# First attention: the loop over the first three groups of heads written out on four engines

### What is the reference?

```python
# x: (4, 256, 512), ctx: (4, 64, 512); 32 query heads in 4 groups of 8, head size 128
h = concat([ctx, layernorm(x)], axis=1)                 # 320 keys for each batch
q = (layernorm(x) @ Wq).reshape(b, 256, 4, 8, 128)
k = (h @ Wk).reshape(b, 320, 4, 128)
v = (h @ Wv).reshape(b, 320, 4, 128)
attn = softmax(einsum('bqhgd,bkhd->bhgqk', q, k) / sqrt(128))
x = x + tanh(g_xattn[0]) * (einsum('bhgqk,bkhd->bqhgd', attn, v) @ Wo)
# then: feed-forward (1376 wide), a second attention (32 heads, 8 groups, 64 keys), feed-forward (1792 wide)
```

### What was edited?

The `Fori` of the first attention is replaced by a Python loop on the four engines, so that the three passes are written out as instructions, with g a constant in each. Nothing is reordered, added to or taken from the work of an engine.

```diff
@@ pe_attn0
-            with pe.Fori(0, KV0 - 1) as g:
+            for g in range(KV0 - 1):
                 for i in range(UNITS0):
                     pe_unit0(pe, g, i, False)
@@ ac_attn0
-            with ac.Fori(0, KV0 - 1) as g:
+            for g in range(KV0 - 1):
@@ ve_attn0
-            with ve.Fori(0, KV0 - 1) as g:
+            for g in range(KV0 - 1):
@@ po_attn0
-            with po.Fori(0, KV0 - 1) as g:
+            for g in range(KV0 - 1):
```

### Where does the old version spend its time?

How to read it: one execution, slowest core, us unless ns; L and a number is a source line. 1 busy time by engine, 2 the same in 40 slices (tenths; PEclk the granted TensorE clock), 3 DMA queues, 4 the chain that set the end, 5 groups by cost and what they waited for, 6 DMA issues and landing times.

```text
span 1655.0 us, 25129 instructions
## 1 busy us (share of the span) xinstructions
PE 1584.6 (96%) x8824; PEld 1350.6 (82%) x8824; DVE 1112.0 (67%) x1882; ACT 794.0 (48%) x1578; POOL 449.5 (27%) x313
## 2 busy tenths in 40 slices
PE   6999999999999999998999998999999999989998
PEld 5788878888788888886787887898898888877887
DVE  5677667766677667778515247888888888884232
ACT  3455444545455445554433334555554554535443
POOL 3021111211121111111344443544544454420000
PEclk8999999999999999999999997999999999999999
DMA  6000100000000000000233331111111110002232
GB/s 186 1 27 26 39 28 27 27 27 26 15 26 26 27 26 26 20 14 7 77 95 96 108 96 39 51 38 38 51 38 38 51 51 19 16 10 61 67 76 82
DMA packets 102481, 74.46 MB, mean 45 GB/s; under 512 B 33904, under 2 KB 89200, under 8 KB 102384
## 3 DMA queue, kind: packets, MB, share of 16 engines
q1 hardware_dynamic: 102384, 73.23, 15.1%
HBM read 71.12 MB, written 2.10 MB: 44 GB/s over the span
## 4 chain that ended last, share of the span: by engine, by line
PE 48%; issue 29%; DVE 12%; POOL 8%; ACT 2%; DMA 0%; DVEq 0%; POOLq 0%; SPq 0%; ACTq 0%
PE bank_a L440 11%; PE bank_s L440 7%; PE bank_t L979 5%; PE bank_o L440 5%; PE bank_s L482 3%; PE bank_b L535 3%; PE bank_t L535 3%; PE bank_t L508 2%; POOL q_rms L1624 2%; POOL wq_lo L883 2%; DVE vw_lo L1520 2%; PE bank_b L979 1%; PE bank_t L1228 1%; DVE q1T_lo L1468 1%; DVE x_sb L1526 1%
## 5 line engine op out<-in xcount | busy, mean ns | idle before, releaser
L902 POOL TENSOR_TENSOR prob<-prob,ones 128x256 f32<-128x256 f32 x64 | 39.3, 615 | 624.7 <-ACT prob L670 624.7
L670 ACT ACTIVATE prob<-bank_s,nmax 128x320 f32<-128x320 f32 x256 | 133.1, 525 | 127.8 <-DVE nmax L783 127.8
L440 PE MATMUL bank_a<-xT_hi,wq_hi 128*128 128x512 f32 (+1 forms) x512 | 180.8, 353 | 1.1 <-DVE qT_lo L793 1.1
L440 PE MATMUL bank_a<-xT_hi,wq_lo 128*128 128x512 f32 (+1 forms) x512 | 174.4, 341 | 0.0
L440 PE MATMUL bank_a<-xT_lo,wq_hi 128*128 128x512 f32 (+1 forms) x512 | 173.8, 339 | 0.0
L716 ACT ACTIVATE pT_hi<-bank_t 128x512 fp32r<-128x512 f32 x192 | 108.2, 597 | 117.9 <-PE bank_t L508 113.0
L783 DVE TENSOR_REDUCE nmax<-bank_s 128x1 f32<-128x320 f32 x256 | 115.7, 486 | 32.1 <-PE bank_s L482 32.1
L508 PE MATMUL bank_t<-ident,prob 128*128 128x128 f32 x768 | 106.9, 276 | 12.6 <-DVE pT_hi L821 6.8
L508 PEld LDWEIGHTS bank_t<-ident,prob 128*128 128x128 f32 x768 | 91.3, 141 | 33.4 <-DVE pT_hi L821 10.7
L811 DVE SCALAR_TENSOR_TENSOR x_sb<-bank_b,gain,x_sb 128x512 f32<-128x512 f32 x128 | 95.2, 744 | 20.4 <-PE bank_b L535 20.4
L440 PEld LDWEIGHTS bank_a<-xT_hi,wq_lo 128*128 128x128 f32 x512 | 96.9, 189 | 12.1
(11 more groups left out here) (238 smaller groups left out, 4765.9 us busy)
## 6 DMA issues: line engine op xcount, KB each, us to landing
stage<-in_wq SPq DMA_DIRECT2D x16, 512.0 KB, 3.7
stage<-in_wo SPq DMA_DIRECT2D x16, 512.0 KB, 3.3
stage<-in_wq1T SPq DMA_DIRECT2D x16, 512.0 KB, 3.6
stage<-in_wo1T SPq DMA_DIRECT2D x16, 512.0 KB, 3.6
stage<-in_wg0T SPq DMA_DIRECT2D x22, 256.0 KB, 2.9
stage<-in_wu0T SPq DMA_DIRECT2D x22, 256.0 KB, 3.3
stage<-in_wd0T SPq DMA_DIRECT2D x22, 256.0 KB, 3.4
stage<-in_wg1T SPq DMA_DIRECT2D x28, 128.0 KB, 2.3
```

The source lines that it names most:

```text
L440: mm = pe.matmul(out_ap, a(c), b(c), start=first and c == chunks[0] and n == 0, stop=last and c == chunks[-1] and n == len(passes) - 1)
L670: ac.activation(prob[:, i % 2, j, 0:KVL0], bank_s[j % 2][:, 0:KVL0], ACT.Exp, bias=nmax[:, j:j + 1], accum_out=rsum[:, i % 2, j:j + 1]).th ...
```

### How long did it take before?

| | |
|---|---|
| time, median of 3 runs | 1655.86 us |
| the profiled execution: its own time | 1656.82 us |
| the profiled execution: span | 1655.0 us |
| PE busy | 1584.6 us (96%) |
| DVE busy | 1112.0 us (67%) |
| ACT busy | 794.0 us (48%) |
| POOL busy | 449.5 us (27%) |
| core's mean granted clock | 0.986 |

### Did it help?

Run time stayed within half a per cent, down by 0.29%.

| | before | after |
|---|---|---|
| time, median (20 runs each, on the same chips) | 1653.51 us | 1649.39 us |
| lowest to highest | 1649.99 to 1657.88 us | 1646.47 to 1650.97 us |
| ratio after / before, 95% interval | | 0.9971 (0.9964 to 0.9978) |
| the profiled execution: its own time / span | 1656.82 / 1655.0 us | 1647.45 / 1645.6 us |

The kernel is faster by 0.29%, 4.8 us by the ratio (0.0029 x 1653.5) and 4.1 us by the medians. The forecast of 1649.2 us lies beside the measured 1649.39 us, but the saving does not: 6.7 us were forecast. The base of the sum, 1655.86 us, was the median of three runs and 2.3 us above that of twenty, and this covered the difference. The forecast gave 0.68 to faster by over 0.3% and 0.25 to within 0.3%; 0.29% falls into the second, with the interval (0.22 to 0.36%) on both sides of the border.

What follows compares the result with a forecast made beforehand. The prediction took TensorE to bound the first attention; 3.4 us and about 3.3 us saved at its two jumps, 6.7 us together, off 1655.86 us gave 1649.2 us, with a range of 1645.5 to 1653.5 us.

Steps and rivals of the forecast that it cites:

- nothing inside a pass would change: Inside the passes of the first attention: register values in waits and the form of the code cost nothing there.
- the written-out step is already in the trace, and each jump becomes one: Step from pass 2 into group 3, first attention: 11.83 us, with a 0.61 us VectorE stall; both jumps become such steps.
- the whole distance of one trace could be taken as the price of a jump: First attention's two jumps: the first gives back 15.20 - 11.83 = 3.4 us, the second, by its similar clock, about 3.3 us.
- this is also the saving of the whole run: Both jumps lie on TensorE's own path, so their sum, 6.7 us, comes off the whole time.
- The feared cost, stalls from fetching the longer code: Longer code, or later loops' shifted fetch: three new gaps of 3.4 us, 10 us, giving 1659.4 us; slower by over 0.3%: 0.07.

### Why the mechanism held and the saving was smaller

**The main cause.** The kernel became faster by 0.29% (ratio 0.9971, 0.9964 to 0.9978, 4.8 us) because TensorE no longer jumps back twice over a body of 2147 instructions, too long to be kept, so that its beginning had to be fetched again at each jump. At each jump it stood idle for 2.4 to 2.7 us, held up by no other engine (the profile's "issue"), and in most cases its clock fell to half behind that; written out, the first matmul of a pass follows the last one of the pass before by 0.23 us. From that last matmul to the first transposes of the second unit of the pass it was 14.59 us in the mean of six jumps and is 11.83 us now: 2.8 us saved at each of two places, 5.5 us in all. Over three traces of each kernel the first attention, from its first to its last score matmul, went from 720.1 to 714.6 us.

**That nothing inside a pass would change: right.** Register values in the waits against constants made no difference where TensorE sets the pace: in the trace before, plain units of the written-out group were as long as those in the loop. The rest of pass 1, behind the step, took 173.86 us before and 173.91 us after.

**That the written-out step is already in the trace, and each jump becomes one: right.** The step from the loop into the last group took 11.83 us, and both new steps take 11.82 and 11.83 us, with the same stall of 0.61 us on VectorE's low part of the values.

**That the whole distance of one trace could be taken as the price of a jump: wrong, and this mis-sized the sum.** 15.20 - 11.83 = 3.4 us and 3.3 us were put in for the two jumps, 6.7 us. That counts a clock at half behind both. In two of three traces of the kernel before the clock stayed at full behind the second jump, and the jump then cost 13.64 - 11.83 = 1.8 us and 13.39 - 11.83 = 1.6 us. The term was 5.5 us in the mean and not 6.7.

**That this is also the saving of the whole run: not quite.** The ratio gives 4.8 us, the ratios of two more jobs (0.9973 and 0.9977) 4.5 and 3.8 us. The part behind the first attention, in which nothing was changed, took 885.4 to 887.8 us in three traces before and 886.5 to 889.7 us in three after, since slow stretches of TensorE fall otherwise on it (a clock of 0.89 or of 0.77 over the same 45 us). It took back 1.7 us in the mean of the traces, and the clock accounts for it (an estimated 2.1 us more at the lower level); that the change causes this isn't shown. With a pause of the jump's size put by hand into the changed kernel, the two steps had 14.87 and 14.95 us and the first attention 720.0 us, as long as before the change, and yet the whole took 0.9978 of the time of the kernel before. That kernel's second attention, where nothing was edited, ran 1.4 us shorter over five passes. So the price of a pause can be read in the stage where it stands, and the end of the run adds differences of its own.

**That the absolute time came out as forecast was luck in part.** It was reckoned from 1655.86 us, the median of three runs; the median of twenty was 1653.51 us. With the right base the same sum gives 1646.8 us, below the 1649.39 us measured. The saving itself, 0.29%, fell just short of the 0.3% that the forecast thought likely (0.68) to be passed.

**The feared cost, stalls from fetching the longer code: not there.** The two instruction queues moved 75 packets instead of 97, as the loop over such a body had to be fetched anew in each pass anyway. With every other loop of the kernel written out too, they moved 107 or 108, and the time went further down if anything (0.9961 and 0.9967).

**What the forecast did not see: the other engines jump as well.** With TensorE alone written out, the ratio was 0.9987 and the first attention took 717.5 us, half of the gain: ScalarE stood idle for 2.58 us at its own jump, and TensorE waited 1.47 us for the copy behind it. With the other three written out and TensorE in its loop nothing was gained (0.9995, and 721.4 us). The change had to be made on TensorE and on others together; whether ScalarE would have been enough beside it was not tried.

**Why this loop and not the others.** It is the length of the body, by one trace of each longer body. The second attention's loop, 871 instructions on TensorE, jumps at 0.09 us each; made 1740 long it still jumped without a pause and without a fetch; made 2608 long it had a pause of 1.54 us put down to issue, a clock at half behind it, 3.5 us lost in that pass, and its code was fetched anew in the second repetition. This agrees with the Trainium skill, Runtime: NRT & Kernel Launch, section "Instruction fetch mechanics", which gives TensorE room for 2048 instructions.

### What carries over to other kernels?

Look at the first instruction behind a loop's jump on every engine: idle time put down to issue, with instruction fetches beside it, says that the body no longer fits. Then the engines that meet there have to be written out together; making the body shorter should do as well, which was tried here only the other way round, by making a short one longer. Price such a place by several traces and not by one where TensorE's clock falls behind it, and take the base from as many runs as the gain is small. A loop whose body fits (1740 instructions on TensorE here) costs next to nothing and need not be written out.

### What did the runs show of the hardware that was not expected?

- Written-out code was fetched with fewer packets (75) than the same work in a loop (97), because the loop's body was too long to stay. Where bodies did stay, writing them out added packets: 107 or 108 with all loops written out.
- Idle TensorE time of 2.4 to 2.7 us was followed by half the clock in four of six jumps and not in the other two, in executions of one program, and the two had the second longest and the shortest idle time of the six (2.64 and 2.38 us); a pause made by a wait for GpSimd (2.35 us idle) was followed by it like one made by a jump.
- ScalarE stood idle for 2.58 us at its jump although its body has only 397 instructions in the trace. In the second attention it has 87, and there the other instruction queue (q14) had no packet from 1180 to 1420 us of the changed kernel. Where between the two its jump becomes dear was not tried.
- A stretch at half clock between 15 and 30 us stood in two of three traces of the kernel before and in none of three after, but also in one of a kernel with the first attention all written out; it belongs to neither.
